# Attention over 14 positions in true f32 on 8 cores: V given up for a second load of x by rows with Wv applied behind the attention, energies on 64x64 tiles, a new order

## The chip, the cores and the metric

The kernel runs on the 8 cores of one Trainium2 chip. Each core takes 128 of the 1024 batches, in 64 steps of two batches ("q" in the code), and no core talks to another. The metric is the device time of the slowest core in microseconds. Before the change it is 560.13 us, the median of 3 runs (560.02 to 560.53). TensorE is called PE, VectorE DVE, ScalarE ACT, GpSimd POOL, and SyncE, whose queue issues the transfers, SP.

## What is computed

```python
x = x + conv_ref(_gn(x), ...)          # x: (1024, 64, 14, 64), f32
# _gn: groups of two neighbouring features, normalised over all 64 channels and 14 positions of a batch
# conv_ref:
q, k, v = x @ Wq.T + bq, x @ Wk.T + bk, x @ Wv.T + bv     # 64 -> 64 features
energy  = einsum('bcqd,bckd->bcqk', q, k)                 # 14 x 14 for each of 65536 (batch, channel)
energy1 = einsum('al,bclv->bcav', w_c, energy)            # rows mixed by a 14 x 14 matrix
energy1 = layernorm(energy1, axis=-1) * ln_g + ln_b
att     = softmax(energy1 / 8, axis=-1)
out     = einsum('bcal,bclv->bcav', att, v)
```

A term of the energy that is the same for all columns of a row falls out in the layer norm, so the kernel folds q and k into one product H = (Wq.T Wk scaled by the group norm) x + a bias, and the energy is H times x. The bias of V passes the softmax unchanged (its rows add up to 1) and is added at the end.

## The kernel before

The host hands x over with features on partitions: for each q a tile of 128 partitions (2 batches x 64 features) by 16 groups of 64 columns, 56 of which hold data (4 channels x 14 positions) and 8 are padding. A pair of q is a unit of attention work (`UNIT` = 2).

For each q these steps run, and every engine has its program written out in one loop over `STEPS`, with semaphores between them:

- DVE takes the statistics of x (`statistics`, L452), PE averages them over groups (L639, L640), POOL makes the scale (`group_scale`, L286 to L292), ACT squares the mean (L398) and scales the weights `wts`, 192 columns: 128 for H, both batches in one block-diagonal matrix, and 64 for V (L391).
- `h_columns` (L664): H for both batches, two products of 128 rows by 128 columns with 448 moving columns. ACT copies H out with its bias into `hbd`, whose rows of one batch are zero in the columns of the other, in two instructions of 64 partitions (L372).
- `energies` (L675): 32 products of 128 contracted rows by 60 columns, 32 moving columns each, into `ps_e`; ACT copies them out (L362).
- `v_rows` (L612): V by rows, 16 products of 64 rows by 120 columns, 64 moving columns; ACT copies V out (L381).
- Once for each unit, `mixing` (L654): two products of 128x128 constants (`mix0`, `mix1`) with 448 moving columns.
- Layer norm and softmax of a unit: DVE L495, L501, L508, L512, L516, L521; ACT L404, L413, L416, L420, L409; POOL L304, four small instructions for a Newton step (L321 to L327), L330, L334, L298, L308, L312. DVE transposes the attention in 32x32 blocks (L527) and SP moves it into a block-diagonal tile `att_bd` with eight transfers (L247).
- `outputs` (L627), seven q behind: 32 products of 56 rows by 64 columns, 56 moving columns, that lie in turn on the four 64x64 quarters of PE's array. DVE adds bias and x in two instructions (`result`, L535), and SP stores (L237).

The names in the trace: `ps_h`, `ps_v`, `ps_e`, `ps_m`, `ps_o` are the PSUM tiles of these products, `xt` is x, `vs` is V, `res` the result. An f32 product stands in the trace as two matmul instructions, so 64 rows of L675 are 32 products.

Of the kernel before, what the change touches and what calls it, by code (L numbers as in the profile page):

```python
# [7 lines left out]
ALU = mybir.AluOpType  # L8
# [4 lines left out]
P = 128  # L13

QUAD = 32
PAIR = 2
SETS = 2
SIDES = 2
UNIT = 2

SIDE_BLOCKS = 8
FOUR = 64

X_SLOTS = 16
V_SLOTS = 8
W_SLOTS = 4
RES_SLOTS = 4
B_SLOTS = 16
BD_SLOTS = 2

O_LAG = 7
STATS_LEAD = 5
# [7 lines left out]
def conv_preact_kernel(nc, x_t, consts, out_t, SEQ, EMB):  # L40

    NP, _, COLS = x_t.shape
    GROUPS = COLS // FOUR
    ROWS = PAIR * SEQ
    DATA = 2 * ROWS
    HALF = GROUPS // 2 * DATA  # L50
    N = GROUPS
    BLOCKS = SIDE_BLOCKS
    NB = UNIT * N
    NU = NP // UNIT
    SCALE = float(EMB) ** -0.5
    assert NP % UNIT == 0 and NP % GN_PAIRS == 0 and UNIT == GN_PAIRS and GROUPS == 2 * BLOCKS
    WIDE = QUAD
    TALL = QUAD * (SETS - 1) + ROWS
    V_ROWS = FOUR + DATA
    assert N * WIDE <= 512  # L60
    assert SETS * EMB == P and ROWS <= QUAD and DATA <= FOUR and HALF <= 448 and UNIT * N * SEQ <= 448

    with ExitStack() as ctx:
# [12 lines left out]
        aw = sb("aw", [P, P + EMB])  # L76
# [4 lines left out]
        minus_half = sb("minus_half", [P, GN_PAIRS])  # L81
        three = sb("three", [P, NB])
# [3 lines left out]
        res = sb("res", [P, RES_SLOTS, 2 * HALF])  # L86
        wts = sb("wts", [P, W_SLOTS, P + EMB])
        hbd = sb("hbd", [P, 2, 2 * GROUPS, SETS, QUAD])
        vs = sb("vs", [P, V_SLOTS, SETS, BLOCKS, EMB])
# [3 lines left out]
        mean_sq = sb("mean_sq", [P, 2, GN_PAIRS])  # L93
        gnsq = sb("gnsq", [P, GN_PAIRS])
        gvar = sb("gvar", [P, GN_PAIRS])
        gve = sb("gve", [P, GN_PAIRS])
        gneg = sb("gneg", [P, B_SLOTS])
        gscale = sb("gscale", [P, B_SLOTS])
# [4 lines left out]
        en = sb("en", [P, 2, 2, UNIT, BLOCKS, PAIR, SEQ])  # L103
# [4 lines left out]
        ssum = sb("ssum", [P, NB])  # L108
        lve = sb("lve", [P, NB])
        lln = sb("lln", [P, NB])  # L110
        lrs0 = sb("lrs0", [P, NB])
        nw = [sb(f"nw{n}", [P, NB]) for n in range(3)]
# [10 lines left out]
        att_t = sb("att_t", [P, 2, 2, UNIT, BLOCKS, QUAD])  # L123
        att_bd = sb("att_bd", [P, BD_SLOTS, SETS, 2, UNIT, BLOCKS, QUAD])

        ps_h = psum("ps_h", [P, SIDES, 512])
        ps_v = psum("ps_v", [P, SETS, BLOCKS * EMB])
        ps_e = psum("ps_e", [P, 512])
        ps_m = psum("ps_m", [P, 512])
        ps_o = psum("ps_o", [P, 2, 512])  # L130
        mixed = ps_m[:, 0:NB * SEQ].rearrange("p (n k) -> p n k", k=SEQ)
        at_small = NB * SEQ
        group_moments = ps_m[:, at_small:at_small + 2 * GN_PAIRS].rearrange("p (n t) -> p n t", t=2)
        at_bias = at_small + 2 * GN_PAIRS
        h_sums = ps_m[:, at_bias:at_bias + GN_PAIRS]
        o_sums = ps_m[:, at_bias + GN_PAIRS:at_bias + 2 * GN_PAIRS]
# [6 lines left out]
        xt_loaded = [sem(f"xt_loaded{k}") for k in range(X_SLOTS)]  # L143
        stored = [sem(f"stored{k}") for k in range(RES_SLOTS)]
# [3 lines left out]
        mean_sq_ready = sem("mean_sq_ready")  # L148
# [12 lines left out]
        v_mm = sem("v_mm")  # L161
        hbd_ready = sem("hbd_ready")
        vs_ready = sem("vs_ready")
# [7 lines left out]
        ssum_ready = sem("ssum_ready")  # L171
        lve_ready = sem("lve_ready")
        lln_ready = sem("lln_ready")
        lrs0_ready = sem("lrs0_ready")
        nw_ready = sem("nw_ready")
# [15 lines left out]
        CLEARED = 9  # L191
        WEIGHTS = 2 + SETS
        MOVES = 2 * SETS * 2
# [25 lines left out]
        def data_columns(q, j):  # L219
            return columns(q, j * COLS // 2, COLS // 2).rearrange("p (g w) -> p g w", w=FOUR)[:, :, 0:DATA]  # L220
# [3 lines left out]

        STEPS = range(-STATS_LEAD, NP + O_LAG)

        @block.sync
        def _(sp):  # L230
            def load(q):
                sp.dma_start(columns(q), x_t[q]).then_inc(xt_loaded[q % X_SLOTS], DMA)

            def store(q):
                k = q % RES_SLOTS
                sp.wait_ge(res_ready, 2 * (q + 1))
                sp.dma_start(out_t[q], res[:, k]).then_inc(stored[k], DMA)  # L237

            def move_attention(u):
                k = u % BD_SLOTS  # L240
                sp.wait_ge(att_t_ready, u + 1)
                after(sp, o_mm, UNIT * (u - BD_SLOTS + 1))
                for c in range(2):
                    for b in range(SETS):
                        for j in range(2):
                            rows, to = FOUR * c + QUAD * b, FOUR * c + ROWS * j
                            sp.dma_start(att_bd[to:to + ROWS, k, b, j].rearrange("p u i w -> p (u i w)"),  # L247
                                         att_t[rows:rows + ROWS, u % 2, j].rearrange("p u i w -> p (u i w)")
                                         ).then_inc(att_moved[k], DMA)
# [3 lines left out]
            for q in STEPS:  # L253
                o, u = q - O_LAG, (q - STATS_LEAD) // UNIT
                if has(o):
                    store(o)
                    if has(o + X_SLOTS):
                        load(o + X_SLOTS)
                if q % UNIT == 1 and unit(u):
                    move_attention(u)  # L260
            for k in range(RES_SLOTS):
                sp.wait_ge(stored[k], len(range(k, NP, RES_SLOTS)) * DMA)

        @block.gpsimd
        def _(pool):
# [70 lines left out]
            for q in STEPS:  # L336
                u = q // UNIT - 1
                if q == -1:
                    scaled_norm_weights()
# [435 lines left out]
```

## Time and profile before

| | before |
|---|---|
| time, median of 3 (range) | 560.13 us (560.02 to 560.53) |
| span of the profiled execution, slowest core (7) | 552.9 us |
| spans of the 8 cores | 543.4 to 552.9 us |
| busy: PE, PEld, DVE, ACT, POOL | 507.1, 402.7, 316.7, 322.2, 270.9 us |
| bytes moved, mean rate | 79.63 MB, 144 GB/s |
| median of the cores of die 0, die 1 | 546.2 us at clock 0.965, 546.9 us at clock 0.965 |

The span is the time of one profiled execution from a core's first to its last instruction; the time of a run is some 7 us longer. "PEld" is the loading of the stationary operand. In the 40 slices each digit is a share in tenths. A chain of waits follows the work back from its last instruction; a piece of it gives its start, its length and the line.

### The profile page before, as it was taken

To read this page: it belongs to the slowest core of one execution; us is meant where nothing else is said; L and a number is where in the kernel's file an instruction comes from. 1 tells how busy PE (TensorE), PEld (TensorE's weight loads), DVE (VectorE), ACT (ScalarE), POOL (GpSimd) and SP (SyncE) were. 2 spreads that over 40 slices of the span, in tenths; PEclk is the share of its full clock that TensorE was granted. 3 is DMA by queue.
4 is the path that set the end of the run, shared out by engine and by line. 5 is a ranking of instruction groups with operands and counts; after the bars stand their busy time and mean duration, and the time that the engine had idled before them with its cause. 6 is when DMAs were issued, how large, how long until landed. Compare 5 with 4: busy or idle time off the path is not lost.

```text
span 552.9 us, 25306 instructions; the slowest of 8 cores (543.4 to 552.9 us)
## 1 busy us (share of the span) xinstructions
PE 507.1 (92%) x10888; PEld 402.7 (73%) x10888; DVE 316.7 (57%) x711; ACT 322.2 (58%) x545; POOL 270.9 (49%) x428
## 2 busy tenths in 40 slices
PE   1899997999999999999999999999999999999422
PEld 1677776778877788777877788877887778877322
DVE  7334474555666655665566566665567666455541
ACT  1567765566666676666766667666666667664100
POOL 3315644554545555544544555554454555554510
PEclk9999998899999999999999999999999999999655
DMA  7920154355653555544555455544554432222333
GB/s 230 334 76 2 36 149 136 124 152 157 178 173 121 171 167 170 167 142 146 178 177 157 130 170 176 165 150 147 161 179 148 162 113 96 92 95 99 101 113 121
DMA packets 29438, 79.63 MB, mean 144 GB/s; under 512 B 5648, under 2 KB 5648, under 8 KB 29328
## 3 DMA queue, kind: packets, MB, share of 16 engines
q1 hardware_dynamic: 29184, 77.62, 44.7%
q8 instruction: 86, 1.41, 1.1%
q10 hardware_dynamic: 144, 0.41, 0.3%
q14 instruction: 24, 0.20, 0.1%
HBM read 33.96 MB, written 29.36 MB: 115 GB/s over the span
## 4 chain that ended last, share of the span: by engine, by line
PE 89%; issue 2%; SPq 2%; DVE 1%; POOL 1%; DMA 1%; DVEq 0%; POOLq 0%
PE ps_e L675 21%; PE ps_v L612 21%; PE ps_h L664 18%; PE ps_o L627 13%; PE ps_m L654 10%; SPq L247 2%; PE ps_m L646 2%; PE ps_m L639 2%; PE ps_m L647 1%; PE ps_m L640 1%; DVE res L535 1%; DMA att_bd<-att_t 1%; POOL att L312 1%; POOL cg L304 0%; DVE esum L495 0%
## 5 line engine op out<-in xcount | busy, mean ns | idle before, releaser
L372 ACT ACTIVATE hbd<-ps_h,h_bias,gscale 64x896 f32<-64x896 f32 x128 | 139.6, 1091 | 60.5 <-PE ps_h L664 58.8
L535 DVE SCALAR_TENSOR_TENSOR res<-ps_o,o_bias,xt 128x448 f32<-128x448 f32 x128 | 81.5, 678 | 149.8 <-PE ps_o L627 149.8
L675 PEld LDWEIGHTS ps_e<-xt,hbd 128*60 128x60 f32 x4096 | 117.8, 135 | 41.1 <-issue 41.1
L675 PE MATMUL ps_e<-xt,hbd 128*60 128x32 f32 x4096 | 124.9, 220 | 0.0
L612 PE MATMUL ps_v<-wts,xt 64*120 64x64 f32 x2048 | 121.7, 269 | 0.0
L612 PEld LDWEIGHTS ps_v<-wts,xt 64*120 64x120 f32 x2048 | 112.9, 182 | 3.9 <-issue 1.3
L304 POOL TENSOR_TENSOR cg<-cent,g_all 128x448 f32<-128x448 f32 x32 | 36.5, 1142 | 159.4 <-DVE cent L501 159.4
L664 PE MATMUL ps_h<-xt,wts 128*128 128x448 f32 x256 | 111.3, 558 | 0.0
L627 PE MATMUL ps_o<-att_bd,vs 56*64 56x56 f32 x4096 | 80.8, 231 | 27.7 <-DMA att_bd<-att_t 12.4
L627 PEld LDWEIGHTS ps_o<-att_bd,vs 56*64 56x64 f32 x4096 | 71.9, 144 | 33.5 <-DMA att_bd<-att_t 17.3
L381 ACT ACTIVATE vs<-ps_v 120x1024 f32<-120x1024 f32 x64 | 65.6, 1024 | 24.0 <-PE ps_v L612 24.0
L452 DVE BATCH_NORM_STATS2 stats<-xt 128x6 f32<-128x448 f32 x128 | 78.0, 617 | 2.1 <-DMA xt<-in_x_t 2.1
L664 PEld LDWEIGHTS ps_h<-xt,wts 128*128 128x128 f32 x256 | 46.9, 194 | 36.5 <-issue 36.3
L404 ACT ACTIVATE sq<-cent 128x448 f32<-128x448 f32 x32 | 18.5, 577 | 89.3 <-DVE cent L501 89.3
L654 PE MATMUL ps_m<-en,const 128*128 128x448 f32 x128 | 58.3, 579 | 0.0
L312 POOL TENSOR_TENSOR att<-ex,rden_s 128x896 f32<-128x896 f32 x32 | 55.1, 1722 | 2.5
L527 DVE STREAM_TRANSPOSE att_t<-att 128x1024 f32<-128x1024 f32 x32 | 39.6, 1237 | 8.8 <-POOL att L312 8.8
L495 DVE TENSOR_REDUCE esum<-ps_m 128x32 f32<-128x448 f32 x32 | 20.0, 625 | 32.1 <-PE ps_m L654 32.1
L334 POOL TENSOR_TENSOR t<-t,b_all 128x448 f32<-128x448 f32 x32 | 36.6, 1144 | 2.5
L362 ACT ACTIVATE en<-ps_e 128x448 f32<-128x448 f32 x64 | 34.8, 544 | 3.5 <-PE ps_e L675 1.9
L308 POOL TENSOR_TENSOR rden_s<-rden,const 128x64 f32<-128x64 f32 x32 | 9.5, 296 | 48.1 <-DVE rden L521 48.1
L330 POOL TENSOR_TENSOR t<-cg,lrs 128x448 f32<-128x448 f32 x32 | 30.4, 950 | 4.6
(57 smaller groups left out, 441.4 us busy)
## 6 DMA issues: line engine op xcount, KB each, us to landing
xt<-in_x_t SPq DMA_DIRECT2D x64, 512.0 KB, 5.0
out_t<-res SPq DMA_DIRECT2D x64, 448.0 KB, 2.9
att_bd<-att_t SPq DMA_DIRECT2D x256, 56.0 KB
const<-in_consts ACTq DMA_DIRECT2D x1, 399.0 KB, 7.0
```

Source lines behind the costliest of these rows:

```text
L312: nc.gpsimd.tensor_tensor(att[:, :, 0:ROWS].rearrange("p n (s k) -> p n s k", s=PAIR), ex[:].unsqueeze(2).to_broadcast([P, NB, PAIR, SEQ]) ...
L334: nc.gpsimd.tensor_tensor(t2[:], t1[:], b_all[:], ALU.add).then_inc(t2_ready, 1)
L372: nc.scalar.activation(hbd[batch(b), q % 2, :, b, 0:ROWS].rearrange("p (y h) w -> p y h w", y=SIDES), ps_h[batch(b), :, 0:HALF].rearrange( ...
L381: nc.scalar.activation(vs[0:V_ROWS, q % V_SLOTS].rearrange("p b i e -> p b (i e)"), ps_v[0:V_ROWS], ACT.Copy).then_inc(vs_ready, 1)
L452: nc.vector.bn_stats(stats[:, q % 2, j], data_columns(q, j)).then_inc(bn_ready, 1)
L527: nc.vector.transpose(att_t[:, u % 2].rearrange("p j u i c -> p (j u i c)"), att[:].rearrange("p n c -> p (n c)")).then_inc(att_t_ready, 1)
L535: nc.vector.scalar_tensor_tensor(out=res[:, q % RES_SLOTS].rearrange("p (i c w) -> p i c w", c=2, w=DATA)[:, :, c], in0=ps_o[:, c, 0:HALF] ...
L612: v = nc.tensor.matmul(ps_v[0:V_ROWS, b, i * EMB:(i + 1) * EMB], columns(q, 2 * i * FOUR, V_ROWS)[batch(b)], wts[batch(b), q % W_SLOTS, P: ...
L627: o = nc.tensor.matmul(ps_o[batch(b), c, i * DATA:(i + 1) * DATA], vs[rows, q % V_SLOTS, b, i], att_bd[rows, u % BD_SLOTS, b, :, q % UNIT, ...
L654: m = nc.tensor.matmul(mixed, part[f"mix{s}"], en[:, u % 2, :, :, :, s].rearrange("p j u i k -> p (j u i) k"), start=s == 0, stop=s == PAI ...
L664: h = nc.tensor.matmul(ps_h[:, j, 0:HALF], wts[:, q % W_SLOTS, 0:P], data_columns(q, j), start=True, stop=True)
L675: e = nc.tensor.matmul(ps_e[FOUR * c:FOUR * c + TALL, m * WIDE:(m + 1) * WIDE], hbd[:, q % 2, 2 * g + j].rearrange("p b w -> p (b w)")[:, ...
```

## The change

The change, in the order of the work:

1. V and its copy out are gone. SP loads x a second time by rows (`xr`, 512 KB for each q: rows of 4 x 32 partitions, 28 of each 32 hold data). The attention is applied to x itself (`attention`, the products of `outputs` with x in the place of V), ACT copies the outcome Z out with the group scale (`z_out`), and Wv is applied to Z afterwards, to the columns of one side in one product.
2. H is made by 64x64 products, one for each batch, on two quarters of the array, and the products Wv Z of an earlier q (`O_GAP` = 10) stand between them on the other two quarters (`columns_and_outputs`). H's copy out is one instruction of 128 partitions and needs no zero blocks.
3. The energies of both batches lie on the four 64x64 quarters, 32 products with 56 moving columns, and go to the same PSUM tile as H, `ps_he`. Each product also makes 28 x 28 blocks between the wrong pairs of channels; four masked mixing matrices (`mix0` to `mix3`) leave them out. `mixing` runs for each q, four products with 224 moving columns.
4. Columns of x carry no padding: 448 KB for each q and not 512. The result is one DVE instruction for a q and not two. The attention moves in four transfers of 32 partitions x 4 KB, not eight of 28 x 2 KB.
5. The second moment of the group norm and the Newton step are made on DVE; ACT's squared mean and one other small ACT instruction go, and four small ones on POOL.
6. All five programs are written in a new order, over units and not over q. Z is made 8 or 9 q behind, the output 10 behind.

```diff
-            def outputs(q):
+            def attention(q):
...
-                            o = nc.tensor.matmul(ps_o[batch(b), c, i * DATA:(i + 1) * DATA],
-                                                 vs[rows, q % V_SLOTS, b, i],
-                                                 att_bd[rows, u % BD_SLOTS, b, :, q % UNIT, i, 0:ROWS],
+                            z = nc.tensor.matmul(ps_z[other(b), c, i * DATA:(i + 1) * DATA],
+                                                 xr[rows, q % R_SLOTS, b, i],
+                                                 att_bd[rows, u % BD_SLOTS, :, n, 0:ROWS],
                                                  start=True, stop=True)
...
-            def mixing(u):
+            def mixing(q):
...
+                for j in range(2):
+                    for s in range(PAIR):
+                        m = nc.tensor.matmul(mixed[:, q % UNIT * N:(q % UNIT + 1) * N], part[f"mix{j * PAIR + s}"],
...
-                    h = nc.tensor.matmul(ps_h[:, j, 0:HALF], wts[:, q % W_SLOTS, 0:P], data_columns(q, j),
+            def columns_and_outputs(q):
+                o = q - O_GAP
...
+                for y in range(SIDES):
+                    if has(q):
+                        for b in range(SETS):
+                            h = nc.tensor.matmul(ps_he[batch(b), y, 0:HALF], wts[batch(b), q % W_SLOTS],
+                                                 side_columns(q, y)[batch(b)], start=True, stop=True)
...
+                    if has(o):
+                        for b in range(SETS):
+                            p = nc.tensor.matmul(ps_o[batch(b), y, 0:HALF], part["wv"][other(b)],
+                                                 zs[other(b), o % Z_SLOTS, side(y)], start=True, stop=True)
...
+            def energies(q, r):
...
+                            e = nc.tensor.matmul(ps_he[HALF_ROWS * c:HALF_ROWS * c + TALL, b, i * DATA:(i + 1) * DATA],
+                                                 hs[batch(b), q % H_SLOTS, 2 * g:2 * g + 2].rearrange(
+                                                     "p j w -> p (j w)")[:, 0:TALL],
+                                                 columns(q, g * DATA, DATA)[batch(b)], start=True, stop=True)
...
+            def load_rows(q):
+                k = q % R_SLOTS
+                after(sp, z_mm, q - R_SLOTS + 1)
+                sp.dma_start(xr[:, k].rearrange("p b i e -> p (b i e)"), x_r[q]).then_inc(xr_loaded[k], DMA)
...
+                if unit(u - 3):
+                    rsqrt_residues(u - 3)
+                    row_scales(u - 3)
```

PE's program in the middle of the kernel before, for one unit less its last steps: a row is a line of the kernel with its output and inputs, the size of the output, and how many follow one another.

```order
L664 MATMUL ps_h<-xt,wts 128x448 [waits hbd_ready,xt_loaded13,wts_ready]
L664 MATMUL ps_h<-xt,wts 128x448
L675 MATMUL ps_e<-xt,hbd 60x32 [waits en_ready,hbd_ready]
L675 MATMUL ps_e<-xt,hbd 60x32 x31
L612 MATMUL ps_v<-wts,xt 120x64 [waits vs_ready,xt_loaded13,wts_ready]
L612 MATMUL ps_v<-wts,xt 120x64 x15
L627 MATMUL ps_o<-att_bd,vs 64x56 [waits res_ready,vs_ready,att_moved1]
L627 MATMUL ps_o<-att_bd,vs 64x56 x31
L639 MATMUL ps_m<-moments,const 128x4 [waits o_bias_ready,cent_ready,gvar_ready,mean_sq_ready]
L640 MATMUL ps_m<-mean_sq,const 128x2
```

And PE's program of the changed kernel for one q, in its steady part. `ps_he` holds H and then the energies, `zs` is Z copied out, `ps_s` the small sums.

```order
L679 MATMUL ps_he<-xt,wts 64x448 [waits zs_ready,en_ready,res_ready,xt_loaded8,wts_ready]
L679 MATMUL ps_he<-xt,wts 64x448
L685 MATMUL ps_o<-zs,const 64x448 x2
L679 MATMUL ps_he<-xt,wts 64x448 x2
L685 MATMUL ps_o<-zs,const 64x448 x2
L635 MATMUL ps_z<-att_bd,xr 64x56 [waits zs_ready,xr_loaded2,att_moved0]
L635 MATMUL ps_z<-att_bd,xr 64x56 x31
L646 MATMUL ps_s<-moments,const 128x4 [waits o_bias_ready,gvar_ready,second_ready]
L647 MATMUL ps_s<-moments,const 128x4
L697 MATMUL ps_he<-xt,hs 60x56 [waits hs_ready]
L697 MATMUL ps_he<-xt,hs 60x56 x31
```

The 16 products of V are gone, the four long ones of Wv stand among those of H, and between H and its energies now stand the 32 products of an earlier attention and the small sums. After the last row come four products of `mixing` for the q before.

DVE's program before, from the centring of one unit on; `esum`, `cent`, `ssum`, `tmax` and `den` are the steps of layer norm and softmax.

```order
L501 SCALAR_TENSOR_TENSOR cent<-esum,ps_m 128x448 [waits sq_ready,cg_ready,esum_ready]
L487 SCALAR_TENSOR_TENSOR h_bias<-ps_m,w_col,gscale 128x2 [waits hbd_ready,gscale_ready,res_ready,mix_mm,bias_mm]
L490 TENSOR_SCALAR o_bias<-ps_m,const 128x2
L508 TENSOR_REDUCE ssum<-sq 128x32 [waits lrs0_ready,sq_ready]
L516 TENSOR_REDUCE den<-ex 128x32 [waits ex_ready]
L452 BN_STATS stats<-xt 128x6 [waits aggr_ready,xt_loaded2]
L521 RECIPROCAL rden<-den 128x32 [waits rdens_ready,den_ready]
```

And DVE's program of the changed kernel at the same place; `lvar` is the row variance, and `lsq`, `lve`, `lrs` are the Newton step.

```order
L553 SCALAR_TENSOR_TENSOR res<-ps_o,o_bias,xt 128x896 [waits stored0,o_mm]
L535 TENSOR_REDUCE den<-ex 128x32 [waits ex_ready]
L540 RECIPROCAL rden<-den 128x32 [waits rdens_ready,den_ready]
L512 TENSOR_REDUCE lvar<-sq 128x32 [waits sq_ready]
L516 TENSOR_TENSOR lsq<-lrs 128x32 [waits lrs0_ready]
L453 BN_STATS stats<-xt 128x6 [waits aggr_ready,xt_loaded10]
L520 SCALAR_TENSOR_TENSOR lve<-lvar,lsq 128x32 [waits lsq_ready]
L526 SCALAR_TENSOR_TENSOR lrs<-lve,lrs 128x32 [waits t1_ready,lve_ready]
L464 SCALAR_TENSOR_TENSOR moments<-moments 128x1 [waits aggr_ready]
L492 SCALAR_TENSOR_TENSOR h_bias<-ps_s,w_col,gscale 128x2 [waits hs_ready,res_ready,gscale_ready,bias_mm]
```

`lsq` waits for two ACT instructions that start from `lvar`, the instruction right ahead of it, with nothing of DVE's own between the two.

## Rows read from the trace of the kernel before

**Rows 1.** The page: span, busy time, and the 40 slices of PE and of bytes.
```profile
span 552.9 us, 25306 instructions; the slowest of 8 cores (543.4 to 552.9 us)
...
PE 507.1 (92%) x10888; PEld 402.7 (73%) x10888; DVE 316.7 (57%) x711; ACT 322.2 (58%) x545; POOL 270.9 (49%) x428
...
PE   1899997999999999999999999999999999999422
...
GB/s 230 334 76 2 36 149 136 124 152 157 178 173 121 171 167 170 167 142 146 178 177 157 130 170 176 165 150 147 161 179 148 162 113 96 92 95 99 101 113 121
```
**Rows 2.** Chain of waits, 250 to 266 us: start us, length us, what.
```profile
250.89 1.08 PE ps_o L627 x64
251.98 0.31 PE ps_m L646 x2
252.29 0.22 PE ps_m L647 x2
252.51 1.61 PE ps_m L654 x4
254.12 1.50 PE ps_h L664 x4
255.63 1.88 PE ps_e L675 x64
257.51 1.83 PE ps_v L612 x32
...
260.96 1.61 PE ps_h L664 x4
```
**Rows 3.** Windows, 100 to 200 us: busy us of each engine, clock, DMA share, GB/s.
```profile
100.00:200.00 100.00, 100.00 (x2212) 79.61 (x2210) 62.52 (x144) 65.28 (x112) 54.01 (x86) 1.00 0.50 152
```
**Rows 4.** Groups of instructions, 100 to 480 us: count, busy us, mean ns, idle before.
```profile
L372 ACT ACTIVATE hbd<-ps_h,h_bias,gscale 64x896 f32<-64x896 f32 x100 | 109.0, 1090 | 47.1 <-PE ps_h L664 45.8
...
L535 DVE SCALAR_TENSOR_TENSOR res<-ps_o,o_bias,xt 128x448 f32<-128x448 f32 x98 | 62.5, 679 | 122.0 <-PE ps_o L627 122.0
...
L381 ACT ACTIVATE vs<-ps_v 120x1024 f32<-120x1024 f32 x49 | 50.2, 1024 | 17.7 <-PE ps_v L612 17.7
...
L362 ACT ACTIVATE en<-ps_e 128x448 f32<-128x448 f32 x49 | 26.7, 544 | 1.2
...
L298 POOL TENSOR_TENSOR t<-t,tmax 128x448 f32<-128x448 f32 x24 | 22.8, 951 | 0.0
...
L508 DVE TENSOR_REDUCE ssum<-sq 128x32 f32<-128x448 f32 x25 | 15.5, 620 | 9.6 <-ACT sq L404 9.6
...
L409 ACT ACTIVATE ex<-t 128x448 f32<-128x448 f32 x24 | 13.6, 568 | 0.0
...
L413 ACT ACTIVATE lln<-ssum,ln_eps 128x32 f32<-128x32 f32 x25 | 7.8, 312 | 0.0
...
L420 ACT ACTIVATE lrs<-lln 128x32 f32<-128x32 f32 x25 | 5.4, 217 | 0.0
L487 DVE SCALAR_TENSOR_TENSOR h_bias<-ps_m,w_col,gscale 128x2 f32<-128x2 f32 x25 | 5.3, 213 | 0.0
```
**Rows 5.** DMA issues: out<-in, queue, count, KB each, median us to landing.
```profile
xt<-in_x_t SPq DMA_DIRECT2D x64, 512.0 KB, 5.0
out_t<-res SPq DMA_DIRECT2D x64, 448.0 KB, 2.9
att_bd<-att_t SPq DMA_DIRECT2D x256, 56.0 KB
```
**Rows 6.** Timeline of SP's queue, the last attention moved: start us, length us.
```profile
535.34 6.33 SPq L247 DMA_DIRECT2D att_bd<-att_t  x8
```
**Rows 7.** Timeline of PE: start us, length us; first H, last mixing, last output.
```profile
17.24 3.33 PE L664 MATMUL ps_h<-xt,wts 128*128 128x448 f32 x4
...
511.45 2.50 PE L654 MATMUL ps_m<-en,const 128*128 128x448 f32 x4
...
546.62 1.97 PE L627 MATMUL ps_o<-att_bd,vs 56*64 56x56 f32 x64 [1.49 <-DVE res L535]
```

More of the change, by code:

```diff
@@ L107, in conv_preact_kernel @@
         sq = sb("sq", [P, NB, SEQ])
-        ssum = sb("ssum", [P, NB])
-        lve = sb("lve", [P, NB])
+        lvar = sb("lvar", [P, NB])
         lln = sb("lln", [P, NB])
         lrs0 = sb("lrs0", [P, NB])
-        nw = [sb(f"nw{n}", [P, NB]) for n in range(3)]
+        lsq = sb("lsq", [P, NB])
+        lve = sb("lve", [P, NB])
         lrs = sb("lrs", [P, NB])
@@ L217, in columns, with side, side_columns, other @@
             return xt[:, q % X_SLOTS, at:at + n]
-        def data_columns(q, j):
-            return columns(q, j * COLS // 2, COLS // 2).rearrange("p (g w) -> p g w", w=FOUR)[:, :, 0:DATA]
+        def side(y):
+            return slice(HALF * y, HALF * y + HALF)
+        def side_columns(q, y):
+            return columns(q, y * HALF, HALF)
         def batch(b):
             return slice(EMB * b, EMB * b + EMB)
-        STEPS = range(-STATS_LEAD, NP + O_LAG)
+        def other(b):
+            return batch(1 - b)
+        UNITS = range(-3, NU + 13)
         @block.sync
@@ L241, in move_attention, with store_and_load @@
                 sp.wait_ge(att_t_ready, u + 1)
[L242 to L249, printed above, removed]
+                after(sp, z_mm, UNIT * (u - BD_SLOTS + 1))
+                for j in range(4):
+                    rows = slice(QUAD * j, QUAD * j + QUAD)
+                    sp.dma_start(att_bd[rows, k, j % 2].rearrange("p n w -> p (n w)"),
+                                 att_t[rows, u % 2].rearrange("p n w -> p (n w)")).then_inc(att_moved[k], DMA)
+            def store_and_load(q):
+                store(q)
+                if has(q + X_SLOTS):
+                    load(q + X_SLOTS)
             for q in range(X_SLOTS):
                 load(q)
[L253 to L259, printed above, removed]
+            for u in UNITS:
+                if has(2 * u + 4):
+                    load_rows(2 * u + 4)
+                if has(2 * u - 4):
+                    store_and_load(2 * u - 4)
+                if unit(u):
                     move_attention(u)
+                if has(2 * u - 3):
+                    store_and_load(2 * u - 3)
+                if has(2 * u + 5):
+                    load_rows(2 * u + 5)
             for k in range(RES_SLOTS):
@@ L316, in normalise_attention, with normalise @@
                     ALU.mult).then_inc(att_ready, 1)
[L318 to L327 removed]
+            def normalise(u):
                 pool.wait_ge(cg_ready, u + 1)
@@ new lines, in _ @@
+            for u in UNITS:
+                if has(2 * u - 1) or has(2 * u - 1 - O_GAP):
+                    columns_and_outputs(2 * u - 1)
+                if has(2 * u - 9):
+                    attention(2 * u - 9)
+                if has(2 * u):
+                    bias_products(2 * u)
+                if has(2 * u - 1):
+                    energies(2 * u - 1, 0)
+                    energies(2 * u - 1, 1)
+                if has(2 * u - 2):
+                    mixing(2 * u - 2)
+                if has(2 * u) or has(2 * u - O_GAP):
+                    columns_and_outputs(2 * u)
+                if has(2 * u - 8):
+                    attention(2 * u - 8)
+                if has(2 * u + 2):
+                    group_means(2 * u + 2)
+                if has(2 * u):
+                    energies(2 * u, 0)
+                    energies(2 * u, 1)
+                if has(2 * u - 1):
+                    mixing(2 * u - 1)
```

555 lines of the change are left out of this document (265 added, 290 removed).

## The prediction

> **What bounds the kernel now.** I read the page first, then the chain of waits, then the windows and the groups of instructions. The page shows PE at nine or ten tenths from the third slice to the thirty-seventh [rows 1]. The reader is to see in the chain that in the middle of the kernel it never leaves PE: one step follows another with no wait for another engine [rows 2]. One unit, that is two q, is there twice 1.83 (V), twice 1.08 (outputs), 0.31 + 0.22 twice (small sums), 1.61 (mixing), 1.50 + 1.61 (H) and twice 1.88 (energies): 3.66 + 2.16 + 1.06 + 1.61 + 3.11 + 3.76 = 15.4 us. In the window from 100 to 200 us the others are busy 62.5% (DVE), 65.3% (ACT) and 54.0% (POOL), and the DMA engines 50% [rows 3]. So 32 units of 15.4 us are 492 us, and the other 61 us of the span are a start without overlap and an end of 41 us after the last mixing begins [rows 7]. The run's 560.1 us lie 7 us above the span; I add these 7 us at the end.
>
> **PE's work after the change.** First the paces. H's product of 128 rows moves 448 columns in 1.50 / 4 = 0.375 us for each of its instructions, 0.84 ns a column [rows 2]. By that the 56 columns of an output instruction would take 47 ns alone, but 64 of them take 1.08 us, 17 ns each: nearly three of the four quarters of the array work at once. Energies move 32 columns and take 29 ns each, V moves 64 and takes 57 ns: these two show no gain from being tiled, and both pay 0.48 ns for each column of the stationary side (60 and 120). It looks as if loading sets their pace.
>
> - V: twice 1.83 us go, -3.7 us a unit.
> - Attention on rows of x: 64 instructions of the shape of today's outputs with 60 rows in place of 56. Twice 1.08, as before.
> - Energies: 64 instructions, 60 columns loaded, 56 moved, on four quarters in turn, the pattern of outputs and not that of today's energies. The ends are 17 ns (1.08 us, outputs) and 29 ns (1.88 us, energies today). I take the first, since shape and turn of quarters are its own: twice 1.05, -1.7 us.
> - Mixing: 8 instructions of 224 columns for each q. At 0.84 ns a column and 2 to 3 ns more each, 1.5 us and 0.1 for the change from small tiles: twice 1.61, +1.6 us.
> - H with Wv Z: 8 products, 16 instructions of 448 columns. If the four quarters work at once they are four rounds of 0.375 us, 1.5 us, plus 0.12 for the change of tiling: 1.63. If two quarters work at once, 3.1 us. If none does, 6.0 us. H alone takes 1.50 to 1.61 today. The nearest row is outputs, where quarters that share rows and quarters that share columns both overlap, so I take 1.63: twice, 3.26, +0.15 us, and the whole of Wv costs nothing.
> - Small sums 1.06, as before.
>
> The sum is 2.16 + 2.10 + 3.22 + 3.26 + 1.06 = 11.8 us a unit, against 15.4.
>
> The last term of the sum is the one a rule speaks against. The rows of H go to one PSUM tile for both batches: rows 0 to 63 of the array write partitions 0 to 63 of the same 448 columns while rows 64 to 127 write partitions 64 to 127. No step of the kernel before does that: outputs keep each half of the rows to a PSUM tile of its own. The Trainium skill, "TensorEngine Tiling (Array Packing)", section "Gotcha 1: PSUM Pressure", says that different row tiles cannot access the same PSUM bank simultaneously. By it the two H products take turns and the pair costs about 3.1 us, by the row of outputs 1.63. I make it a rival below.
> A second rule touches the loads. The Trainium skill, "TensorE: Matmul & The Clock Gate", section "Part 3: Packing small matmuls", says a weight load overlaps a running matmul only when the row group differs. H today loads 128 columns between instructions on the same rows, and four still take 1.50 us [rows 2], no more than their columns. The row disagrees for long products; by the rule each round would be some 0.03 us longer, 0.25 us a unit.
>
> **Is PE still what ends last?** DVE is busy 0.625 x 15.4 = 9.6 us a unit. The three Newton instructions and two second moments come to it, five of about 0.2 us (213 ns for the like, [rows 4]); one result of 896 columns for two of 448 saves some 0.15 us twice. That is 10.3 us. The new order adds a wait: `lsq` stands right behind `lvar` and needs ACT's logarithm and exponential, 0.31 + 0.22 us and three hand-overs of 0.1, so about 0.8 us in which DVE does nothing. The queue behind it is the statistics, the Newton step and then everything for the next unit. DVE comes to about 11.1 us, 0.7 below PE.
> ACT: a copy of 448 columns takes 544 ns and one of 1024 takes 1024 ns, so 896 take 0.92. Energies and Z twice each are 3.7 us, H twice 1.09 (one instruction where two stood), the rest some 2.2 us: 8.1. Today 0.653 x 15.4 = 10. POOL loses four small ones, about 7.3 us.
> One loop ties them. DVE's maxima let POOL subtract (0.95), ACT exponentiate (0.57), and only then does ACT copy out the next H (1.09), on which PE's energies wait. From those energies it goes on over ACT's copy (0.92), the logarithm and exponential (0.7 with hand-overs), `lsq` and then DVE's work up to the next maxima (about 4.6, with the result, the transpose and the group norm). With 0.95 for the energies and the hand-overs this is 10.9 us for each unit. It is less than PE's 11.8, but three chains within 8% of one another don't fit without gaps. I take 12.0 us a unit, with 11.6 and 13.0 as ends.
> H and the energies now share a PSUM tile, so PE can't make the next H before ACT has copied the energies: 0.92 us and about 0.35 of hand-overs, hidden behind 1.6 us of mixing. H's own copy, 1.09 + 0.35, is hidden behind 1.08 of attention and 0.53 of small sums, with 0.2 us to spare.
>
> **Transfers.** A unit moves 2 x 512 + 2 x 448 + 8 x 56 = 2368 KB now and 2 x (448 + 512 + 448) + 512 = 3328 KB afterwards [rows 5]. The engines' share of 50% of 15.4 us grows in proportion to 10.8 us. In the second slice, loads alone ran at 334 GB/s [rows 1], at which 3.41 MB take 10.2 us. That is 85 to 90% of the unit and below PE. Loads are issued two units ahead or more, so their own delay is hidden; the moved attention has to land within some 8 us. SP spends 6.33 us on eight of its transfers [rows 6], at the same price 3.2 us on four, and has 6 loads and stores of about 0.5 us each beside them.
>
> **Start and end.** The first H starts at 17.2 us and takes 3.3 us [rows 7]; with its copy and first energies the first unit begins at about 23. The attention starts four units later. Those four hold no attention, and H's copy is then not covered: 11.8 - 2.2 + 2 x 0.9 = 11.3 us each, 45 us. Then come 28 full units, 336 us. After the last mixing, 39 us remain today, of which two moves of 6.3 us; these shrink by 3.2 each, and a copy of Z and Wv's product come to the chain, some 3 us at half clock: 35 us. The span is 23 + 45 + 336 + 35 = 439 us, and with the 7 us outside it 446 us. That is 20% less than 560.
>
> **Rivals.**
> - The two halves of the array's rows take turns in one PSUM tile, or the hardware pairs only two of the long products. Each H with Wv Z is 3.1 us: 14.8 us a unit, 14.3 in the first four. 23 + 57 + 414 + 33 + 7 = 534 us. For it: no row shows that placement. Against it: outputs overlap nearly threefold.
> - Transfers or the loop set the pace. If the DMA engines need a fifth more for a byte when eight cores read 1.4 times as much, 10.8 becomes 13 us, and with waits of the moved attention 13.5: 23 + 47 + 378 + 36 + 7 = 491 us. For it: 85 to 90% of the measured best rate; against: the DMA engines did keep that rate in the second slice.
> - Slower than before. The quarters don't overlap at all on long products, as V's and the energies' pace of today could be read: 6.0 us in place of 1.63, 20.5 us a unit, 23 + 57 + 574 + 35 + 7 = 696 us. It decides from 3.8 us for each H with Wv Z on, since then a unit is 16.1 us and the time is 560.
> - The change gives nothing, because the time is not PE's. The chain contradicts this [rows 2].
>
> **Chances.** The forecast, 12.0 us a unit and 446 us, with its own range of 430 to 476: 0.70. Transfers or the loop, 476 to 510: 0.12. Turns in PSUM, about 534: 0.09. No overlap, slower: 0.05. Under 430: 0.03; near 560: 0.01. Runs of this kernel can tell 0.2% from no change. Faster 0.94, same 0.01, slower 0.05. The range from 428 to 500 leaves out the PSUM case, the slow case and a part of the second.
>
> **What would show it.** In the profile after: H with Wv Z in the chain at about 1.6 us for each q (3.1 or 6 for the rivals); energies near 1.05 (1.9 if loading sets the pace); mixing at 1.6; a unit at 12 us in the timeline of PE; DVE idle some 0.8 us before `lsq`; the DMA share at 0.85 to 0.9 in the middle. The prediction is wrong if PE stands idle for several us a unit, before the attention for want of `att_bd` or `xr` (transfers), or before the energies for want of `hs` (the loop), or if its steps fill a unit of over 13 us.

## The result

| | before | changed |
|---|---|---|
| time, median of 4 (range) | 560.33 us (560.02 to 564.82) | 530.23 us (528.92 to 531.21) |
| ratio, 95% interval | | 0.9477 (0.9428 to 0.9526) |
| span of the profiled execution, slowest core | 552.9 us | 527.1 us |
| busy: PE, DVE, ACT, POOL | 507.1, 316.7, 322.2, 270.9 us | 440.7, 338.6, 249.9, 251.9 us |
| bytes moved, mean rate | 79.63 MB, 144 GB/s | 111.16 MB, 211 GB/s |

In some executions the cores of one die run slower; such runs count in the medians and not in the ratios.

The change makes the kernel 5% faster. The forecast was 446 us with a range to 500 us, so 84 us of the expected gain of 114 us did not come. The page of the changed kernel:

```profile
span 527.1 us, 23106 instructions; the slowest of 8 cores (514.0 to 527.1 us)
...
PE 440.7 (84%) x9992; PEld 325.5 (62%) x9992; DVE 338.6 (64%) x804; ACT 249.9 (47%) x385; POOL 251.9 (48%) x300
...
PE   1798898988897799696988979979888798999785
...
PEclk9999999999889989797997979999989799999989
...
q1 hardware_dynamic: 33792, 109.07, 66.9%
q8 instruction: 79, 1.29, 1.1%
...
PE 78%; issue 12%; ACT 3%; DVE 3%; DMA 2%; POOL 1%; POOLq 0%; SPq 0%; ACTq 0%; DVEq 0%
```

The row of PE that stood at nine tenths, but for its seventh slice [rows 1], now falls to six and seven again and again. The chain holds 12% of "issue": time in which PE waited for nothing that the profile can name. Next to it stands a queue that the prediction did not look at: q8, 79 transfers of 16 KB each. It brings PE's program. The trace holds 20,274 instructions of PE, its waits included, which are 257 for each of the 79 pieces; in the kernel before it holds 22,127, and there are 86 pieces, again 257 each.

The chain in the middle of the changed kernel shows both the steps that were priced and the time that was not (start us, length us, what):

```profile
251.87 0.37 PE ps_he L679 x2
252.23 0.01 PE ps_o L685 x2
252.24 0.37 PE ps_he L679 x2
252.62 0.93 PE ps_z L635 x64
253.54 0.32 PE ps_s L646 x2
253.86 0.22 PE ps_s L647 x2
254.08 0.37 PE ps_he L697 x16
254.45 0.40 issue
254.85 0.88 PE ps_he L697 x45
255.74 1.71 PE ps_m L662 x8
257.45 0.52 PE ps_he L679 x2
257.97 0.01 PE ps_o L685 x2
257.99 0.36 PE ps_he L679 x2
...
259.11 0.81 PE ps_z L635 x54
259.92 0.77 issue
260.69 0.38 PE ps_z L635 x7
261.07 0.31 PE ps_s L653 x2
261.39 0.22 PE ps_s L654 x2
261.61 1.03 PE ps_he L697 x64
262.64 1.71 PE ps_m L662 x8
```

A round of the long products, two instructions of H (L679) and two of Wv Z (L685), takes 0.37 us, and the Wv products add 0.01 to those of H. For one q attention takes 0.93, energies 1.03, mixing 1.71. Before, the same steps took 1.08, 1.88 and 1.61, mixing once for a unit and not for each q [rows 2]. The loss lies between the steps, twice in the middle of 32 like products that wait for nothing. The timeline of PE shows the longest such gap of this stretch (start us, length us, what, idle time before it):

```profile
273.28 0.98 PE L697 MATMUL ps_he<-xt,hs 64*60 64x56 f32 x54
278.92 0.64 PE L697 MATMUL ps_he<-xt,hs 64*60 64x56 f32 x10 [4.65 <-issue]
279.49 2.98 PE L662 MATMUL ps_m<-en,const 128*128 128x224 f32 x7
```

54 of the 64 instructions of one q's energies run, then PE stands for 4.65 us, then the other ten run. Seven instructions of mixing behind it take 2.98 us, where eight take 1.78 elsewhere: the granted clock is 0.50 there, the lower of its two levels (1.2 and not 2.4 GHz). The windows say the same (core 6: busy us and instructions of PE, PEld, DVE, ACT, POOL, then granted clock, DMA share, GB/s):

```profile
273.00:279.00 6.00, 1.35 (x62) 1.20 (x65) 1.77 (x4) 1.85 (x5) 3.10 (x3) 0.95 1.01 275
279.00:285.00 6.00, 6.00 (x30) 3.71 (x34) 1.93 (x8) 1.35 (x3) 2.08 (x2) 0.50 0.14 53
170.00:270.00 100.00, 84.90 (x2033) 64.54 (x2031) 67.75 (x165) 50.22 (x78) 48.06 (x58) 0.91 0.72 221
```

In the six microseconds of the gap the DMA engines are full. In the middle of the kernel PE issues 2033 matmul instructions in 100 us; a unit has 312, so it takes 15.3 us where 12.0 was forecast. Between 70 and 480 us the waits of PE are:

```profile
PE ps_he L697 <- issue: 42.1, 20, 4.7
PE ps_z L635 <- issue: 3.5, 5, 1.6
PE ps_o L685 <- issue: 3.3, 2, 1.7
```

With the smaller ones that is 54 us of standing still, 53 of them with no releaser. The mean clock there is 0.92, worth up to 32 us more over these 410 us. The two together, 86 us, are about what is missing.

The list of transfers ties the gaps to q8. Between 60 and 470 us there are 22 places inside a group of like products where the next instruction starts over 0.9 us after the last. Every one of these gaps ends 1.2 to 1.7 us (median 1.4) after one of the 16 KB pieces of program has landed. For the gap above, the pieces start at 266.9 and 276.0 us, 9.1 us apart; the latter lands at 277.2, and PE goes on at 278.9. Attention and energies of one q, which stand 0.54 us apart, use 256 loads and matmuls, about a whole piece, within 2.5 us.

A count of PE's instructions leaves no doubt that this is the cause. Number PE's instructions in the trace in order, from zero on, waits included. On the eight cores of this execution there are 180 such gaps from 60 to 470 us. Each of the 180 stands right before an instruction whose number leaves 187 when divided by 256, and the pieces landed by then are as many as the whole quotient. For the gap of 4.65 us the number is 10,171, that is 39 x 256 + 187, and 39 pieces have landed, the 39th at 277.2. PE has run everything that it was given and goes on with the first instruction of the piece that has just come. The other eleven profiles of this document, the one before the change among them, have 1,311 such gaps (the kernel with hardly any traffic counted up to 400 us), and all of them stand at that same place and fit the number of pieces landed.

The same numbering shows the margin. With hardly any traffic (a run below, core 6, pieces from 60 to 400 us) a piece starts to move when PE still has 125 to 291 instructions to go before the first one in it, 210 in the median. In the changed kernel the median is 127; 14 of 55 pieces start with fewer than 50 left, six of them with none.

The Trainium skill, "Runtime: NRT & Kernel Launch", section "Instruction fetch mechanics", says that the sequencer brings its program by a DMA queue of its own in 16 KiB blocks of 256 instructions, and that this is mostly hidden. The trace agrees on the block and the queue. It is not hidden here: 53 us of gaps. The Trainium skill, "DMA: Bandwidth & Descriptors", section "Queues, rings and completion order", says each DMA engine goes round its queues by whole packets of some 9 to 17 descriptors. By that a block would wait behind a packet of bulk data; the trace shows that blocks come late, and the runs below show that bulk data make them late, but none shows the packet as such.

### The profile page after: what moved, and what is told of

Its sections match the earlier page's. It is cut to its first block, busy times and chain, and to the rows that moved or that the text cites. A ratio compares the mean times of both kernels' runs of the same rounds, so it can differ in the third digit from the quotient of the medians.

```text
span 527.1 us, 23106 instructions; the slowest of 8 cores (514.0 to 527.1 us)
## 1 busy us (share of the span) xinstructions
PE 440.7 (84%) x9992; PEld 325.5 (62%) x9992; DVE 338.6 (64%) x804; ACT 249.9 (47%) x385; POOL 251.9 (48%) x300
## 2 busy tenths in 40 slices
DMA packets 34038, 111.16 MB, mean 211 GB/s; under 512 B 5136, under 2 KB 5136, under 8 KB 33936
## 3 DMA queue, kind: packets, MB, share of 16 engines
q8 instruction: 79, 1.29, 1.1%
## 4 chain that ended last, share of the span: by engine, by line
PE 78%; issue 12%; ACT 3%; DVE 3%; DMA 2%; POOL 1%; POOLq 0%; SPq 0%; ACTq 0%; DVEq 0%
PE ps_m L662 24%; PE ps_he L679 20%; PE ps_he L697 15%; PE ps_z L635 11%; PE ps_o L685 2%; ACT hs L380 2%; PE ps_s L646 2%; PE ps_s L653 2%; DMA const<-in_consts 1%; PE ps_s L647 1%; PE ps_s L654 1%; DMA att_bd<-att_t 1%; DVE res L553 1%; DVE stats L453 1%; POOLq L57 0%
## 5 line engine op out<-in xcount | busy, mean ns | idle before, releaser
L380 ACT ACTIVATE hs<-ps_he,h_bias,gscale 128x896 f32<-128x896 f32 x64 | 70.2, 1097 | 134.4 <-PE ps_he L679 118.1
L662 PE MATMUL ps_m<-en,const 128*128 128x224 f32 x512 | 132.6, 408 | 1.4 <-issue 1.3
L685 PE MATMUL ps_o<-zs,const 64*64 64x448 f32 x512 | 117.2, 571 | 7.8 <-DVE res L553 4.4
L697 PE MATMUL ps_he<-xt,hs 64*60 64x56 f32 x4096 | 81.6, 227 | 47.6 <-issue 42.1
L679 PE MATMUL ps_he<-xt,wts 64*64 64x448 f32 x512 | 118.2, 579 | 2.6 <-issue 1.5
L662 PEld LDWEIGHTS ps_m<-en,const 128*128 128x128 f32 x512 | 104.8, 215 | 8.9 <-issue 1.7
L697 PEld LDWEIGHTS ps_he<-xt,hs 64*60 64x60 f32 x4096 | 70.2, 139 | 52.2 <-issue 44.7
L635 PEld LDWEIGHTS ps_z<-att_bd,xr 60*64 60x64 f32 x4096 | 75.5, 136 | 38.2 <-issue 30.3
L553 DVE SCALAR_TENSOR_TENSOR res<-ps_o,o_bias,xt 128x896 f32<-128x896 f32 x64 | 73.3, 1146 | 38.7 <-PE ps_o L685 38.5
L635 PE MATMUL ps_z<-att_bd,xr 60*64 60x56 f32 x4096 | 77.6, 219 | 6.9 <-issue 3.5
L679 PEld LDWEIGHTS ps_he<-xt,wts 64*64 64x64 f32 x512 | 32.4, 140 | 54.4 <-issue 54.4
L516 DVE TENSOR_TENSOR lsq<-lrs 128x32 f32<-128x32 f32 x32 | 10.1, 315 | 68.1 <-ACT lrs L414 68.1
L685 PEld LDWEIGHTS ps_o<-zs,const 64*64 64x64 f32 x512 | 32.6, 139 | 16.5 <-issue 15.0
```

What stands on the lines that cost most here:

```text
L380: nc.scalar.activation(hs[:, q % H_SLOTS, :, 0:ROWS].rearrange("p (y g) w -> p y g w", y=SIDES), ps_he[:, :, 0:HALF].rearrange("p y (g w) ...
L553: nc.vector.scalar_tensor_tensor(out=res[:, q % RES_SLOTS].rearrange("p (y w) -> p y w", y=SIDES), in0=ps_o[:, :, 0:HALF], scalar=o_bias[: ...
L635: z = nc.tensor.matmul(ps_z[other(b), c, i * DATA:(i + 1) * DATA], xr[rows, q % R_SLOTS, b, i], att_bd[rows, u % BD_SLOTS, :, n, 0:ROWS], ...
L662: m = nc.tensor.matmul(mixed[:, q % UNIT * N:(q % UNIT + 1) * N], part[f"mix{j * PAIR + s}"], en[:, q // UNIT % 2, q % UNIT, :, :, j, s].r ...
L679: h = nc.tensor.matmul(ps_he[batch(b), y, 0:HALF], wts[batch(b), q % W_SLOTS], side_columns(q, y)[batch(b)], start=True, stop=True)
L685: p = nc.tensor.matmul(ps_o[batch(b), y, 0:HALF], part["wv"][other(b)], zs[other(b), o % Z_SLOTS, side(y)], start=True, stop=True)
```

## The experiments

Theory A: PE runs out of program, because its 16 KB pieces wait behind bulk transfers. Theory B: the loop over DVE, ACT and POOL that the prediction named holds PE up. The count above shows the first half of A; the runs are to show whether bulk transfers are what makes the pieces late. B has this for it in the changed kernel, the largest wait of DVE (in these lists: us in total, times, longest us):

```profile
DVE lsq L516 <- ACT lrs L414: 68.1, 32, 5.7
```

| run | time, us (median) | ratio to before (95%) | PE idle with no releaser, 70 to 440 us, slowest core |
|---|---|---|---|
| before | 560.3 | | 3.7 us |
| changed | 530.2 | 0.9477 (0.9428 to 0.9526) | 50.5 us |
| changed, again | 528.7 | 0.9326 (0.9252 to 0.9401) | 45.7 us |
| rows of x loaded once | 483.5 | 0.8616 (0.8536 to 0.8695) | 27.3 us |
| before, with 33.5 MB more | 596.4 | 1.0651 (1.0575 to 1.0727) | 21.2 us |
| lsq later | 530.1 | 0.9470 (0.9411 to 0.9529) | 55.4 us |
| 8 slots for rows | 526.6 | 0.9418 (0.9353 to 0.9483) | 52.6 us |
| paced | 509.4 | 0.9051 (0.8890 to 0.9211) | 39.9 us |
| hardly any traffic | 448.8 | 0.8037 (0.7953 to 0.8122) | 3.9 us |
| paced, lsq later | 496.6 | 0.8889 (0.8838 to 0.8940) | 31.3 us |
| paced, rows in halves | 501.8 | 0.8960 (0.8888 to 0.9033) | 35.4 us |
| paced, both | 505.6 | 0.9003 (0.8947 to 0.9058) | 38.5 us |

Each ratio compares a kernel with runs of the kernel before on the same chip, which is why it and not the time is to be compared across rows. The changed kernel was measured twice, on two chips, and its two intervals do not touch. So a difference of 1.5% between rows of different chips shows nothing.

**Rows of x loaded once.** From the seventh q on, the rows of x are those of an earlier q, and PE's wait for them asks for the first load only; nothing else is left out.

```diff
-                sp.dma_start(xr[:, k].rearrange("p b i e -> p (b i e)"), x_r[q]).then_inc(xr_loaded[k], DMA)
+                if q < R_SLOTS:
+                    sp.dma_start(xr[:, k].rearrange("p b i e -> p (b i e)"), x_r[q]).then_inc(xr_loaded[k], DMA)
```

> The changed kernel, but x by rows is loaded for the first six q only; later q read what lies there, so the output is not the reference's. PE's program is the same to the last instruction. Transfers fall from 109 to about 79 MB. Theory A (PE runs out of instructions, because the 16 KB pieces of its own program wait behind bulk transfers): PE's idle time inside a group of like products, 54 us between 70 and 480 us in the changed kernel, falls below 15 us, a unit comes to 12 to 12.5 us, and the run to 445 to 465 us. Theory B (the loop over DVE, ACT and POOL that the prediction named, with DVE standing still before lsq): traffic is not part of it, so the run stays at 520 to 530 us.

Measured: 483.5 us, ratio 0.862. Of PE's waits between 70 and 440 us 24.5 us are left on the energies and some 3 on others, on the slowest core (clock 0.970); on core 6 (clock 0.982, last line) it is 14.5 us:

```profile
PE ps_he L698 <- issue: 24.5, 17, 3.5
PE ps_z L636 <- issue: 2.5, 3, 1.5
...
PE ps_he L698 <- issue: 14.5, 15, 1.8
```

B falls as the cause of the loss: no instruction that computes changed, and 9% of the time went. A holds in kind and not in size, since the gaps about halve and don't go. The DMA share is still 0.6 on the mean, and it comes in bursts.

**The kernel before with more bytes.**

```diff
                 sp.dma_start(out_t[q], res[:, k]).then_inc(stored[k], DMA)
+                if q >= SPARE:
+                    sp.wait_ge(spared[q % SPARE], fills(q - SPARE, SPARE))
+                sp.dma_start(spare[:, q % SPARE], x_t[q]).then_inc(spared[q % SPARE], DMA)
```

> The kernel before with one more load of 512 KB for each q, into a tile that nobody reads: 33.5 MB more, nothing else. Theory A: PE, which in the kernel before never waits between 100 and 480 us, now shows gaps inside its groups of products too. It issues 680 instructions and weight loads in 15.4 us against 624 in 11.8 us, and traffic is 3.4 MB in 15.4 us and not in 11.8, so less than in the changed kernel: 570 to 600 us. Theory B: 559 to 562 us, since nothing that computes has changed.

Measured: 596.4 us, 6.5% slower than before, with a load nobody waits for. In the kernel before PE stood 3.7 us between 70 and 440 us; now it stands 21.2. Here is a gap of 3.72 us between the outputs, with the lower clock behind it (0.50 from 387.2 to 391 us), where mixing takes 3.33 us:

```profile
382.78 0.31 PE L635 MATMUL ps_o<-att_bd,vs 56*64 56x56 f32 x1
386.81 0.47 PE L635 MATMUL ps_o<-att_bd,vs 56*64 56x56 f32 x6 [3.72 <-issue]
387.21 0.58 PE L654 MATMUL ps_m<-gshift,aw 128*128 128x2 f32 x2
387.65 0.57 PE L655 MATMUL ps_m<-gshift,const 128*128 128x2 f32 x2
388.08 3.33 PE L662 MATMUL ps_m<-en,const 128*128 128x448 f32 x4
```

So traffic alone makes more of these gaps, without anything else of the change.

**lsq later.**

```diff
                     row_variances(u - 2)
-                    rsqrt_squares(u - 2)
                 if has(2 * u + 4):
                     statistics(2 * u + 4, 0)
+                if unit(u - 2):
+                    rsqrt_squares(u - 2)
```

> The changed kernel with DVE's lsq moved behind the statistics that followed it, so that DVE has 0.5 us of its own work while ACT makes logarithm and exponential. Theory A: within 1% of the changed kernel (525 to 535 us). Theory B: DVE's 68 us of waiting before lsq shrink by 0.5 us x 32 = 16 us at least, and the run by as much or more, 505 to 515 us.

Measured: 530.1 us, no change. DVE's wait before lsq does fall, from 68.1 to 43.1 us, and DVE waits elsewhere instead: its time is not what the run lacks. That PE's gaps make most of this wait can be seen in the changed kernel at the gap of 4.65 us. ACT's copy of the energies waits for PE, the logarithm and exponential stand behind that copy, and DVE's longest wait before lsq comes out of it:

```profile
279.60 0.92 ACT L372 ACTIVATE en<-ps_he 128x896 f32<-128x896 f32 x1 [4.75 <-PE ps_he L697]
281.01 0.19 DVE L516 TENSOR_TENSOR lsq<-lrs 128x32 f32<-128x32 f32 x1 [5.75 <-ACT lrs L414]
```

**Eight slots for rows, 18 for x.**

> The changed kernel with 8 slots for x by rows in place of 6, and 18 for x in place of 20. SP then does not stop before a load of rows until an old attention is done, and stores and loads go out more evenly. Theory A: the same bytes in the same time but in less dense bursts, so part of the gaps goes: 505 to 525 us. Theory B: 525 to 535 us.

Measured: 526.6 us, ratio 0.942 against 0.948 and 0.933 for the changed kernel. Within what these runs can tell that is no gain, so this one decides nothing. Nor did the edit spread the transfers as was expected: SP no longer stops before a load of rows, but it stops before the stores instead, 260 us in all, until DVE's result is there, and the loads behind a store then go out in a row.

**Paced.** With the same 8 and 18 slots, each load waits for a step of DVE:

```diff
-                    load_rows(2 * u + 4)
+                    paced(lrs_ready, u + 1, load_rows, 2 * u + 4)
...
-                    store_and_load(2 * u - 4)
+                    store(2 * u - 4)
                 if unit(u):
                     move_attention(u)
+                if has(2 * u - 4 + X_SLOTS):
+                    paced(esum_ready, u + 2, load_again, 2 * u - 4)
+                if has(2 * u - 5 + X_SLOTS):
+                    paced(cent_ready, u + 2, load_again, 2 * u - 5)
                 if has(2 * u - 3):
-                    store_and_load(2 * u - 3)
+                    store(2 * u - 3)
                 if has(2 * u + 5):
-                    load_rows(2 * u + 5)
+                    paced(lvar_ready, u + 2, load_rows, 2 * u + 5)
```

> All bytes and all compute as in the changed kernel, with 8 slots for rows and 18 for x, and SP's seven bulk transfers of a unit spread over DVE's program: each load waits for one of DVE's steps (the row scales, the row sums, the centring, the row variances), so that no more than about 1 MB should be on its way at once. Theory A in its strict form (a piece of program waits behind what is queued ahead of it in that moment): the gaps of PE halve, 490 to 510 us. Theory A in its loose form (only the mean load of the DMA engines counts): 520 to 530 us, as with 8 slots alone (526.6).

Measured: 509.4 us, ratio 0.905, clear of the run with the slots alone. The same bytes and the same compute, only issued at other times. The DMA share is 0.75 between 170 and 270 us, not less than the 0.72 of the changed kernel:

```profile
170.00:270.00 100.00, 87.47 (x2093) 65.57 (x2084) 70.04 (x165) 50.96 (x82) 50.70 (x59) 0.91 0.75 230
```

So the loose form of A, in which only the mean load counts, is out. The time lies in the range of the strict form, but the gaps fall from 52.6 us with the slots alone to 39.9, and not to half. Where the changed kernel bunches can be read from SP's waits: a load of rows stops the queue until an old attention is done, and stores, loads and moves stand behind it:

```profile
SPq L236 <- PE ps_z L635: 194.1, 31, 11.9
SPq L241 <- DVE res L553: 71.8, 41, 4.7
```

**Hardly any traffic.** The kernel computes with the x of the first 20 q and the rows of the first six, and stores only the last three results; the waits for the other transfers are left out.

```diff
+                if q < R_SLOTS:
+                    sp.dma_start(xr[:, k].rearrange("p b i e -> p (b i e)"), x_r[q]).then_inc(xr_loaded[k], DMA)
...
+                if q >= NP - RES_SLOTS:
+                    sp.dma_start(out_t[q], res[:, k]).then_inc(stored[k], DMA)
-                if has(q + X_SLOTS):
-                    load(q + X_SLOTS)
```

> The changed kernel with its compute whole but hardly any bulk transfer: x is loaded for the first 20 q, rows of x for the first six, and only the last three results are stored; later q compute on what lies there. The attention still moves. Theory A: with some 17 MB moved after the start PE's gaps go, a unit takes 11.8 to 12.2 us as the prediction had it, 440 to 452 us. If part of the remaining loss of the run with rows loaded once (483 us) were DVE's loop, this one would stay above 465 us.

Measured: 448.8 us. In a window of it and in PE's longest waits (between 60 and 400 us):

```profile
170.00:270.00 100.00, 97.73 (x2576) 75.41 (x2569) 88.28 (x207) 63.52 (x99) 62.18 (x75) 1.00 0.21 48
```
```profile
PE ps_he L696 <- ACT hs L380: 3.9, 17, 0.7
PE ps_he L696 <- issue: 3.9, 7, 0.8
```

2576 matmul instructions in 100 us are 12.1 us a unit, at full clock. This is the kernel that the prediction priced, 12.0 us a unit and 446 us, and everything between it and 530 us comes with the traffic.

The loop of theory B is there all the same. Between 70 and 370 us DVE is busy 261.7 us and waits 33.8, most of it before lsq, 1.0 us a unit, where 0.8 was forecast:

```profile
DVE lsq L516 <- ACT lrs L414: 23.4, 24, 1.5
```

With 295.5 of 300 us taken, DVE is by then as full as PE.

**Paced, with lsq later; paced, with rows in two halves; both.**

> The paced kernel (loads and stores spread over DVE's steps, 509.4 us) with lsq behind the statistics. If fetching of PE's program is all that is left, the order of DVE does not matter and the time stays within 1% of the paced kernel, 504 to 515 us. If pacing has laid the loop open, 8 to 16 us are gained: 494 to 502 us.

Measured: 496.6 us, ratio 0.889, in the range of the loop laid open. But the interval overlaps that of the paced kernel (0.8890 to 0.9211). Between 170 and 270 us this kernel has 2304 matmul instructions, the paced one 2093:

```profile
170.00:270.00 100.00, 93.03 (x2304) 70.92 (x2292) 78.93 (x180) 57.82 (x91) 54.70 (x65) 0.97 0.79 246
```

PE's idle time with no releaser falls too, from 39.9 to 31.3 us. The loads of this kernel wait for steps of DVE, so a new place of lsq also shifts the loads. Whether the gain, if it is one, comes from the loop or from the loads stays open.

> The paced kernel with each load of rows in two transfers of 256 KB, the second of the pair one or two DVE steps after the first, so nine bulk transfers a unit and not seven. If the length of a burst is what delays a piece of program, the gaps shrink again: 496 to 506 us. If the mean load is by now the limit, 505 to 515 us.

Measured: 501.8 us, ratio 0.896. Its interval and that of the paced kernel overlap, so the gain of halves is not shown.

> The paced kernel with both edits: lsq behind the statistics (alone 496.6 us) and rows loaded in halves (alone 501.8 us). If their gains add up, 487 to 493 us; if both only ease the same gaps, 494 to 500 us.

Measured: 505.6 us, ratio 0.900. The edits don't add up; neither expectation names this outcome. The kernel with both is not better than either alone. Its interval just misses that of lsq later alone (0.8947 against 0.8940), but on another chip, so the three can't be put in order with certainty. What is shown is that each of the paced kernels beats the changed one, whose run beside the last one gave:

> The changed kernel as it is, beside the last one on the same chip, for a fair distance between the two: 524 to 534 us by either theory.

528.7 us, ratio 0.933. The lowest ratio found is that of the paced kernel with lsq later, 11% faster than before, where the change alone is 5 to 7%.

## Where the prediction held and where it failed

**PE's steps were priced well.** H with Wv Z was priced at 1.63 us; in the chain from 257.45 us its rounds are 0.54 and three of 0.37 or 0.38, 1.66 in all. Energies: 1.05 forecast, 1.03 measured, not the 1.9 that 0.48 ns for each loaded column would give. Attention: 1.08 forecast, 0.93 measured. Mixing: 1.61 forecast, 1.71 measured. These two misses nearly cancel out, and with the small sums the steps add up to 11.7 us a unit, against 11.8.

The rival from "TensorEngine Tiling (Array Packing)" of the Trainium skill, section "Gotcha 1: PSUM Pressure", that row tiles take turns in one PSUM bank, is out. Before the first attention H stands alone, with no Wv Z beside it:

```profile
33.09 1.72 PE L679 MATMUL ps_he<-xt,wts 64*64 64x448 f32 x8
```

Its eight instructions would take 3.0 us one after another at 0.375 us each [rows 2]. They take 1.72 us, so the two halves of the rows write the 448 columns of one PSUM tile at once. The rival in which long products do not overlap is out with it.

**Unit, start and end without traffic held, the total in part by luck.** With hardly any traffic the unit is 12.1 us against 12.0. The second to fourth unit of the changed kernel, ahead of the first attention, take 11.3 to 11.4 us against 11.3 (the terms shown there, 11.8 - 2.2 + 1.8, add up to 11.4), and the attention starts at 67 us against 68. The last mixing ends 37 us before the end of the kernel with hardly any traffic, against 35. But that its 448.8 us lie so near 446 is partly luck. Its span is 448.4 us against 439 forecast, and the 7 us added for what lies outside the span are wrong. They came from setting the span of one execution, 552.9 us, against the median of others. Within one and the same execution the time is only 1.7 to 2.2 us above the slowest core's span, wherever both are known.

**The failed step is "Transfers", which put the cost of the traffic to PE at nothing.** It counted bytes against the engines' rate, found 85 to 90% of a unit and called the transfers hidden, since each has units of time to land. It asked who waits for x, for the rows and for the attention. It did not ask who else uses the DMA engines. The program of PE does: 1.29 MB in 79 pieces, each needed within a few microseconds. PE did not stand where the prediction would have looked, before the attention for `att_bd` or `xr` or before the energies for `hs`, but in the middle of its groups. The rival "transfers or the loop set the pace", at 491 us, named the right resource, the wrong mechanism (a higher price of a byte, and a late attention) and a size of 45 us where 84 were lost. The price of the bytes was right: a DMA share of 0.72 of 15.3 us is 11.0 us a unit, against 10.8. So the DMA engines are 72% busy in the middle and not 90%, and PE is slowed before they are full on the mean.

The sign stood in the prediction's own first rows. It read PE at nine tenths or more from the third slice on, but the seventh slice is a seven [rows 1]. There the kernel before has the same gap (start us, length us), and it too ends 1.5 us after a piece has landed:

```profile
91.50 2.92 issue
```

**The term that was left out** was some 3 us a unit: nearly two thirds of it gaps (53 us) and the rest the lower clock after them (at most 32). No term of the sum allowed PE to stand with nothing to wait for.

**The loop** was named as the tie that costs 0.2 us a unit. With hardly any traffic a unit is 12.1 us where the measured steps add up to 11.7, so 0.4 us for the loop and the few gaps left. In the changed kernel it hands PE's gaps on, which lsq moved by itself does not mend; in the paced kernel moving it may help (0.905 to 0.889, intervals that overlap).

## What to carry to other kernels

When a change adds traffic to a kernel bound by PE, ask of the DMA engines not only whether the data arrive in time, but whether the program does: 2.4 pieces of 16 KB for each unit here, and groups of small products use one up in 2.5 us. Look for "issue" inside a group of like instructions and for the instruction queue in the list of queues. Number the engine's instructions: if the gaps stand a whole number of pieces apart, 256 instructions here, it is the program that is late. Loads that are not urgent are worth spreading over the unit, by waits on compute steps, since a burst can delay the program; here that alone took some 4% off (0.905 against 0.942).

## What the runs showed of the hardware

- PE stops in the middle of a group of products with no wait, up to 4.65 us. It goes on, at the first instruction of a 16 KB piece of its program (256 instructions), 1.2 to 1.8 us after that piece has landed: 180 of 180 gaps on the eight cores of the changed kernel. 33.5 MB of traffic that no instruction uses slow a kernel by 6.5% this way.
- With hardly any traffic a piece starts to move 125 to 291 instructions of PE ahead of its first instruction; in the changed kernel 0 to 267.
- Behind the gap of 4.65 us the granted clock is 0.50 from 279 to 285 us. Eight mixing instructions behind another gap take 2.92 us in place of 1.71.
- Four matmul instructions of 448 columns on the four 64x64 quarters of the array, two of H and two of Wv Z, take 0.37 us a round (an f32 product is two instructions). Two halves of the rows write the same columns of one PSUM tile, in different partitions, at the same time: eight instructions of H alone in 1.72 us.
- In a group of 64 instructions with 56 moving columns, a quarter each (60 rows by 64 columns or 64 by 60), PE takes 15 to 16 ns an instruction: 0.93 us for the attention, 1.03 for the energies.
